# First stage: the context mixed ahead of the value-output product, and key weights split by VectorE and GpSimd

**Profiler page.** One profiled execution on the slowest core, in us unless ns is written; L12 is line 12 of the kernel. 1 busy time (PEld: TensorE's weight loads), 2 busy tenths in 40 slices (PEclk: granted clock), 3 DMA queues, 4 the chain that ended last, 5 costly groups with the idle time before them and its releaser, 6 DMA issues.

```text
span 215.5 us, 5488 instructions; the slowest of 8 cores (214.5 to 215.5 us)
## 1 busy us (share of the span) xinstructions
PE 207.4 (96%) x1405; PEld 186.8 (87%) x1405; DVE 159.3 (74%) x378; ACT 144.5 (67%) x305; POOL 135.0 (63%) x207
## 2 busy tenths in 40 slices
PE   6989999899999999999999899999999999989995
PEld 5968877699899999999898688999999989978884
DVE  1555567989999878778935868999999968874452
ACT  3577685578788766686836637669888768665350
POOL 1046669959998675739850686158988966629200
PEclk9999999999999999999999999999999999999999
DMA  5986992476676454534300047744662061200000
GB/s 95 291 266 186 289 325 72 134 187 201 160 209 157 148 157 121 151 109 126 117 2 3 2 37 237 238 126 115 156 149 99 3 158 38 100 0 3 0 3 24
DMA packets 11757, 26.91 MB, mean 125 GB/s; under 512 B 1456, under 2 KB 6336, under 8 KB 11728
## 3 DMA queue, kind: packets, MB, share of 16 engines
q1 hardware_dynamic: 11728, 26.57, 43.4%
HBM read 26.42 MB, written 0.15 MB: 123 GB/s over the span
## 4 chain that ended last, share of the span: by engine, by line
PE 88%; DMA 4%; issue 2%; DVE 2%; ACT 2%; SPq 1%; DVEq 0%; ACTq 0%
PE cmix_ps L1089 22%; PE scores_ps L957 18%; PE g_ps L957 8%; PE q_bank L957 7%; PE pT_ps L1062 7%; PE x_ps L1100 7%; PE pT_ps L957 5%; DMA raw_vo<-weights 4%; PE cmix_ps L957 4%; PE q_bank L983 2%; PE pT_ps L1070 2%; PE x_ps L957 2%; PE q_bank L1176 2%; PE pT_ps L1298 1%; PE pT_ps L1157 1%
## 5 line engine op out<-in xcount | busy, mean ns | idle before, releaser
L365 POOL TENSOR_TENSOR w_kq_parts<-raw_kq,w_kq_parts 128x256 fp32r<-128x256 f32 x72 | 51.1, 740 | 20.8 <-ACT w_kq_parts L459 18.9
L365 POOL TENSOR_TENSOR w_vo_parts<-raw_vo,w_vo_parts 128x256 fp32r<-128x256 f32 x72 | 51.1, 744 | 9.4 <-ACT w_vo_parts L459 9.4
L1089 PE MATMUL cmix_ps<-probsT,c_parts 128*128 128x256 f32 x384 | 49.8, 285 | 0.4 <-ACT probsT L502 0.4
L1089 PEld LDWEIGHTS cmix_ps<-probsT,c_parts 128*128 128x128 f32 x384 | 47.5, 191 | 0.9 <-issue 0.6
L487 ACT ACTIVATE cT_raw<-scores_ps,softmax_stats 128x512 f32<-128x512 f32 x33 | 22.7, 691 | 9.4 <-DVE softmax_stats L721 8.4
L712 DVE TENSOR_REDUCE softmax_stats<-scores_ps 128x1 f32<-128x512 f32 x33 | 22.4, 680 | 2.4 <-PE scores_ps L957 2.3
L502 ACT ACTIVATE probsT<-pT_ps 128x512 fp32r<-128x512 f32 (+1 forms) x34 | 18.0, 583 | 8.2 <-PE pT_ps L1062 7.8
L745 DVE TENSOR_TENSOR probsT<-pT_ps,probsT 128x512 fp32r<-128x512 f32 (+1 forms) x34 | 21.3, 666 | 2.7 <-ACT probsT L502 2.0
L737 DVE TENSOR_SCALAR cT_raw<-cT_raw,softmax_stats 128x512 f32<-128x512 f32 x32 | 19.4, 641 | 1.7
L459 ACT ACTIVATE w_kq_parts<-raw_kq 128x1024 fp32r<-128x1024 f32 x18 | 19.1, 1062 | 2.1 <-DMA raw_kq<-weights 1.2
L379 POOL TENSOR_TENSOR bias_products<-q_rows,pair_rows_sb 128x256 f32<-128x256 f32 x16 | 12.6, 789 | 10.2 <-DVE q_rows L688 10.2
(11 more groups left out here) (170 smaller groups left out, 407.0 us busy)
## 6 DMA issues: line engine op xcount, KB each, us to landing
raw_vo<-weights SPq DMA_DIRECT2D x19, 512.0 KB, 4.3
raw_kq<-weights SPq DMA_DIRECT2D x18, 512.0 KB, 5.8
pair_rows_sb<-query_rows SPq DMA_DIRECT2D x16, 128.0 KB, 4.2
pair_rows_sb<-key_shift_rows SPq DMA_DIRECT2D x16, 128.0 KB, 5.3
raw_kq<-first_weights SPq DMA_DIRECT2D x2, 256.0 KB, 4.5
cT_raw<-cT SPq DMA_DIRECT2D x1, 512.0 KB, 6.4
c_raw<-c_rows SPq DMA_DIRECT2D x1, 512.0 KB, 5.5
pair_rows_sb<-up_bias_row SPq DMA_DIRECT2D x1, 512.0 KB, 5.5
```

The costliest lines, as they stand in the source:

```text
L365: ins = nc.gpsimd.tensor_tensor(wS[half][:, s, LO, at], raw[half][:, n % RAW_SLOTS, at], wS[half][:, s, HI, at].bitcast(F32), ALU.subtract)
L1089: ins = nc.tensor.matmul(cmix_ps[:, j], cS[:, s, c, j * P:(j + 1) * P], probsT[:, part, c], start=(c == 0 and (part, s) == (HI, LO)), stop ...
```

**Starting point.**

| | us |
|---|---|
| time, median of 3 runs | 218.28 (218.02 to 234.7) |
| time of the profiled execution | 217.02 |
| span of its slowest core | 215.5 |
| TensorE busy in the span | 207.4 (96%) |
| VectorE busy | 159.3 (74%) |
| ScalarE busy | 144.5 (67%) |
| GpSimd busy | 135.0 (63%) |
| TensorE in the chain that ended last | 88% |

**Computes.**

```python
# stage 0
q, k, v = h_english @ w_q.T, h_lojban @ w_k.T, h_lojban @ w_v.T
probs = softmax(q @ k.T / sqrt(256))
x = h_english + alpha * ((probs @ v) @ w_o.T)
# twice, with its own weights
h = layer_norm(x, scale, offset)
qh, kh, vh = (h @ wq + bq), (kv_in @ wk + bk), (kv_in @ wv + bv)   # 16 heads of 128
kh, vh = concatenate([kh, bias_k]), concatenate([vh, bias_v])      # one more row
x = x + (softmax(qh @ kh.T / sqrt(128)) @ vh) @ wo + bo
# once
x = x + gelu(layer_norm(x) @ w_fc1 + b_fc1) @ w_fc2 + b_fc2
```

**Patch.** Stage 0 multiplies in another order: the probabilities mix the context rows first (`first_mix`, 16 matmuls), and the result is multiplied by `vo` (`first_out`, 6 matmuls). The high context part times the two parts of the probabilities is one matmul of 256 columns; its two halves are added by a ScalarE copy and a VectorE addition. The context rows are loaded earlier, their high part is copied by VectorE, and the low part is made half by GpSimd and half by VectorE. For the halves "kq" of pairs 1 to 4, VectorE makes the low part of the keys' columns and GpSimd only that of the queries' columns, and `keys` waits for the former alone. One fewer head of keys stands ahead of the queries of pair 1, and one more behind them; ScalarE's splits of the first two "vo" halves come later.

```diff
-KEY_BANKS = ((S1, S0, G, C, S1, S0, G, C, X, G), (Q, G, Q, S0, S1, G, C, S0, G, C, X, G))
+KEY_BANKS = ((S1, S0, G, C, S1, X, G, C, X, G), (Q, G, Q, S0, S1, G, C, S0, G, C, X, G))
-ROW_KEYS, QUERY_KEYS, LATE_KEYS = ((3,), (6, 7)), ((4, 5), ()), ((6,), (8,))
+ROW_KEYS, QUERY_KEYS, LATE_KEYS, SHIFT_KEYS = ((3,), (6, 7)), ((), ()), ((4, 5), (8,)), ((6, 7), (9,))
+FIRST_PAIRS = 4
+KEYS_BEHIND_LN = (5, 4)
...
             load_half(1, 0)
+            sp.dma_start(c_raw[:], c_dram).then_inc(d_c, 16)
             load_half(2, 0)
...
             sp.dma_start(vecs[:], vec_dram).then_inc(d_vecs, 16)
-            sp.dma_start(c_raw[:], c_dram).then_inc(d_c, 16)
...
+            pool.wait_ge(c_in_hi, 1)
+            nc.gpsimd.tensor_tensor(cS[:, LO, 0:TC // 2], c_rows[:, 0:TC // 2], cS[:, HI, 0:TC // 2].bitcast(F32), ALU.subtract).then_inc(c_in_lo, 1)
             for n in range(1, 4):
-                split_lo(n, 0)
+                split_lo(n, 0, LO_PIECES // 2)
...
+            def first_mix_parts_hi():
+                act.wait_ge(first_mix_done, 1)
+                nc.scalar.activation(last_v_add, x_ps[:, :, 1], ACT.Copy).then_inc(first_half_ready, 1)
+                act.wait_ge(first_sum_ready, 1)
+                nc.scalar.activation(first_mixS[:, HI], x_ps[:, :, 0], ACT.Copy).then_inc(first_mix_hi, 1)
...
+            probsT_hi(0)
             split_hi(2, 0)
-            probsT_hi(0)
-            for j in range(2):
-                context_outputs_hi(j)
+            keys_hi(0, 0)
             split_hi(3, 0)
-            keys_hi(0, 0)
-            split_hi(4, 0)
+            first_mix_parts_hi()
...
+            first_keys_parts_lo(1)
+            dve.wait_ge(d_c, 16)
+            nc.vector.tensor_copy(cS[:, HI].rearrange("p c d -> p (c d)"), c_raw[:]).then_inc(c_in_hi, 1)
             dve.wait_ge(vo_hi, 1)
             nc.vector.tensor_tensor(voS[:, LO], vo_ps, voS[:, HI].bitcast(F32), ALU.subtract).then_inc(vo_lo, 1)
             for j in range(2):
                 probsT_lo(0, j)
-            for j in range(2):
-                context_outputs_lo(j)
+            dve.wait_ge(c_in_hi, 1)
+            nc.vector.tensor_tensor(cS[:, LO, TC // 2:TC], c_rows[:, TC // 2:TC], cS[:, HI, TC // 2:TC].bitcast(F32), ALU.subtract).then_inc(c_in_lo_dve, 1)
+            first_keys_parts_lo(2)
+            keys_lo(0, 0)
+            first_mix_sum()
...
-            keys_lo(0, 0)
+            first_mix_parts_lo()
+            first_keys_parts_lo(3)
...
-                pe.wait_ge(w_lo[0], n)
+                pe.wait_ge(w_lo[0], n) if n > FIRST_PAIRS else pe.wait_ge(first_keys_lo, n)
...
+            def first_mix():
+
+                pe.wait_ge(c_in_hi, 1)
+                for context_part in (HI, LO):
+                    for c in range(TC):
+                        if c % 2 == 0:
+                            pe.wait_ge(t_lo, c // 2 + 1) if context_part == HI else pe.wait_ge((c_in_lo, c_in_lo_dve)[c // 2], 1)
+                        for j in range(DC):
+                            context = cS[:, context_part, c, j * P:(j + 1) * P]
+                            if context_part == HI:
+                                nc.tensor.matmul(x_ps[:, j], context, probsT[:, 0:2, c, 0], start=(j == 0 and c == 0), stop=False)
+                            else:
+                                ins = nc.tensor.matmul(x_ps[:, j, 0], context, probsT[:, HI, c, 0], start=False, stop=(j == DC - 1 and c == TC - 1))
+                ins.then_inc(first_mix_done, 1)
 
             def first_out():
...
+                pe.wait_ge(vo_lo, 1)
+                pe.wait_ge(first_mix_hi, 1)
+                product(out_ps, [(lambda s, c=c: first_mixS[:, s, c], lambda s, c=c: voS[:, s, c]) for c in range(DC)],
+                        late=0, lo_ready=lambda: pe.wait_ge(first_mix_lo, 1)).then_inc(o_done, 1)
...
             transposes(0)
-            for j in range(2):
-                context_outputs(j)
-            for k in range(2):
-                keys(0, k)
+            keys(0, 0)
+            first_mix()
+            keys(0, 1)
             first_out()
-            for k in range(2, 5):
+            for k in range(2, 4):
                 keys(0, k)
             ln_transposes(0)
-            keys(0, 5)
+            keys(0, 4)
...
```

More of the change, by code:

```diff
@@ L161, in build_program @@
         vo_ps = columns(cmix_ps[:]).rearrange("p (c d) -> p c d", d=D)
-        cvo_ps = [bank.rearrange("p (c d) -> p c d", d=D) for bank in (columns(x_ps[:]), q_bank[:])]
         up_ps = [bank[:, 0:UP_W] for bank in (scores_ps[:, 0], scores_ps[:, 1], columns(g_ps[:]), columns(cmix_ps[:]))]
@@ L177, in build_program @@
         mixS = sb("mixS", [P, 2, 2, QN], F32R)
-        voS, cvoS = cmS[:].rearrange("p s c h q -> p s c (h q)"), kS[:, max(KEY_PAIRS) - 1].rearrange("p s h (c d) -> p s (h c) d", d=D)
+        voS, first_mixS = cmS[:].rearrange("p s c h q -> p s c (h q)"), kS[:, max(KEY_PAIRS) - 1, :, 0, 0:DC * QN].rearrange("p s (c q) -> p s c q", c=DC)
         def pair_columns(parts):
@@ L194, in build_program @@
         q_rows, bias_products = sb("q_rows", [QN, PW]), sb("bias_products", [QN, PW])
+        c_rows = c_raw[:].rearrange("p (c d) -> p c d", d=D)
         probs = cT_raw[:].rearrange("q (h t) -> q h t", h=2)
@@ L235, in build_program @@
         w_hi, w_lo = [sem(f"w_{s}_hi") for s in ("kq", "vo")], [sem(f"w_{s}_lo") for s in ("kq", "vo")]
[L237 to L241, removed]
+        in_hi, cT_hi, c_in_hi, vo0_hi, vo_hi, first_keys_hi, first_half_ready, first_mix_hi, q_hi, g_hi, k_hi, exp_done, eb_done, t_hi, c_hi, v_add_done, x_hi, gelu_done, gelu_hi = (
+            sem(s) for s in ("in_hi", "cT_hi", "c_in_hi", "vo0_hi", "vo_hi", "first_keys_hi", "first_half_ready", "first_mix_hi", "q_hi", "g_hi", "k_hi", "exp_done", "eb_done", "t_hi", "c_hi", "v_add_done", "x_hi", "gelu_done", "gelu_hi"))
+        chain, in_lo, cT_lo, vo_lo, c_in_lo_dve, first_keys_lo, first_sum_ready, first_mix_lo, q_rows_ready, q_lo, g_lo, k_lo, lb_ready, shift_ready, probs_ready, rz_ready, t_lo, c_lo, first_term_ready, mix_ready, x_lo, x_added, stage_bias_used = (
+            sem(s) for s in ("dve_chain", "in_lo", "cT_lo", "vo_lo", "c_in_lo_dve", "first_keys_lo", "first_sum_ready", "first_mix_lo", "q_rows_ready", "q_lo", "g_lo", "k_lo", "lb_ready", "shift_ready", "probs_ready", "rz_ready",
                              "t_lo", "c_lo", "first_term_ready", "mix_ready", "x_lo", "x_added", "stage_bias_used"))
@@ L244, in build_program @@
             sem(s) for s in ("warm_ready", "var_ready", "xn_ready", "h_hi", "h_full_ready", "h_lo", "gelu_hi_dve", "gelu_lo", "result_ready"))
-        q_done, qT_done, vo_done, cvo_done, g_done, k_done, s_done, t_done, bc_done, c_done, x_done, o_done, lnT_done, up_done, geluT_done, down_done = (
-            sem(s) for s in ("q_done", "qT_done", "vo_done", "cvo_done", "g_done", "k_done", "s_done", "t_done", "bc_done", "c_done", "x_done", "o_done",
+        q_done, qT_done, vo_done, first_mix_done, g_done, k_done, s_done, t_done, bc_done, c_done, x_done, o_done, lnT_done, up_done, geluT_done, down_done = (
+            sem(s) for s in ("q_done", "qT_done", "vo_done", "first_mix_done", "g_done", "k_done", "s_done", "t_done", "bc_done", "c_done", "x_done", "o_done",
                              "lnT_done", "up_done", "geluT_done", "down_done"))
@@ L286, in load_half @@
                         sp.wait_ge(w_lo[half], n - RAW_SLOTS)
+                    if half == 0 and RAW_SLOTS < n <= RAW_SLOTS + FIRST_PAIRS:
+                        sp.wait_ge(first_keys_lo, n - RAW_SLOTS)
                 sp.dma_start(raw[half][:, n % RAW_SLOTS], w_dram[n, half]).then_inc(d_raw[half][n % RAW_SLOTS], 16)
@@ L357, in _, with split_lo @@
             pool.wait_ge(consts_ready, 1)
-            def split_lo(n, half):
+            def split_lo(n, half, first=0):
                 pool.wait_ge(w_hi[half], n)
                 s = n % SLOTS[half]
-                for piece in range(LO_PIECES):
+                for piece in range(first, LO_PIECES):
                     at = slice(piece * HALF // LO_PIECES, (piece + 1) * HALF // LO_PIECES)
@@ L383, in spread_weights @@
                 pool.wait_ge(rz_ready, n)
-                pool.wait_ge(bc_done, n - 1) if n > 1 else pool.wait_ge(c_in_lo, 1)
+                pool.wait_ge(bc_done, n - 1) if n > 1 else pool.wait_ge(c_in_lo_dve, 1)
                 for h in range(2):
@@ L400, in _ @@
             ln_rstd(0)
-            split_lo(4, 0)
+            split_lo(4, 0, LO_PIECES // 2)
             for l in range(LAYERS):
@@ L404, in _ @@
                 if l == 0:
+                    bias_products_of(n0)
                     split_lo(n0 - 1 + AHEAD[0], 0)
[L406 to L409, removed]
                     bias_products_of(n0 + 1)
@@ L533, in normalized_hi, with first_keys_parts_hi @@
                     nc.scalar.activation(hT[:, HI, c], lnT_ps[c], ACT.Identity, bias=ln_vec(k, 1, c), scale=ln_vec(k, 0, c)).then_inc(h_hi, 1)
-            def context_outputs_hi(j):
```

(70 more changed lines are left out.)

**Estimate beforehand.** TensorE was taken to bound the kernel from 20 us on; about 2.0 us less matmul work, less 0.3 us for new waits against the filled gap, gave 1.7 us and 216.6 us, with a range of 215.2 to 218.3 us.

**Outcome.** The edit saved 1.0% of the run time.

The changed kernel took 215.59 us (median of 4 runs, 215.28 to 216.34) beside 218.71 us for the kernel before; the ratio of the two is 0.9898, with a 95% interval of 0.9867 to 0.9929. Timed once more, beside the first three experiments, it took 215.33 us against 217.32 us, ratio 0.9881 (0.9823 to 0.9939). Some executions of either kernel were slowed by a lower granted clock; they are in the medians but not in the ratios, so a gain is read from the ratio. It is about 1.0 to 1.2%, some 2.2 to 2.6 us.

A forecast was written before the change was run, and what follows sets the result against it.

The forecast's parts named there:

- TensorE bounds the kernel from 20 us on: TensorE, busy 10.00 of 10, 11.09 of 12, 17.91 of 18 us: matmul time cut from the first stage reaches the end.
- The size of the saving: First stage on TensorE: matmuls of 3.25 and 1.60 us removed, 2.8 us added, about 2.0 us less work.
- new waits and the filled gap about cancel, less 0.3 us: TensorE: waits brought by the change about equal the idle time filled before pair 1's softmax, with a 0.3 us loss.
- nearly covered: First stage: the round from mix through sum to output product is hidden by one head of keys, about 1.5 us.
- The net of 1.7 us: Whole kernel: 2.0 us of saved matmuls less 0.3 us of loss gives a gain of 1.7 us.
- The forecast of 216.6 us: Time of the whole changed kernel, with 0.90 chance of lying within 2%.
- VectorE takes some 4 us more: VectorE: added key and context splits, a wider copy and two additions, less two remainders, make some 4 us more.
- The copy of the context, estimated at 1.3 us: VectorE: the copy twice as wide was estimated at 1.3 us.
- two subtractions of 128x512, taken at 0.69 us: VectorE: the four key splits of 128x512 it takes over were priced at 0.69 us each.
- neither sets TensorE's pace between 20 and 30 us: GpSimd loses half of four splits and of the context split, ScalarE some copies; neither limits TensorE at 20 to 30 us.
- the 0.9 us that TensorE idled between 30 and 42 us: Pair 1's softmax: a fifth head of keys behind the queries, 1.5 us, should fill part of TensorE's 0.9 us idle.

The follow-up runs named there:

- the first three experiments: Three runs from the changed kernel: shared split given back to GpSimd, 220.49 us; old product order, 217.43 us; six heads of keys ahead of pair 1's queries, 216.95 us.

**Why the prediction was right.**

The main cause: mixing the context first takes 2.0 us of matmuls off TensorE in a stretch where nothing hides them. The old order held it for 4.68 us, the new one for 2.67 us. With only the old product order put back (and with it the context's later load and splits), and the two other parts kept (the split of the key weights shared by VectorE and GpSimd, and the one head of keys moved behind pair 1's queries), the kernel took 217.43 us, a ratio of 0.999 (0.995 to 1.003) to the kernel before, where the whole change took 215.33 us in the same comparison. From the value-output product to the queries of pair 3 the kernel before needed 28.7 us, the changed one 26.7 us or less, and the one with the old product 29.0 us.

Point by point:

- That TensorE bounds the kernel from 20 us on, so that matmul time saved there reaches the end: right in the main. TensorE was 17.91 of 18 us busy between 42 and 60 us in both kernels. The stretch up to pair 3's queries became 2.0 us shorter on the slowest core, and the span 1.8 us (215.5 to 213.7 us). Behind those queries every core of the changed kernel needed some 0.5 us more (173.1 to 173.4 us, before 172.5 to 173.0 us), a loss that was not forecast and whose cause stays open.
- The size of the saving, forecast as 2.0 us (4.85 us out, 2.8 us in): 4.68 us out and 2.67 us in, 2.0 us.
- That new waits and the filled gap about cancel, less 0.3 us: within the stretch they cancelled without that loss, and by other terms than were named. Counted from start to start, the first two heads of keys hold TensorE 0.69 us longer (2.75 and 3.44 us); 0.38 us of this is the wait for the mixed context's high part, which had been called nearly covered. From there to pair 3's queries the same matmuls take 0.63 us less (18.79 and 18.16 us). Gone are 0.57 us before pair 1's transposes, 0.29 us before a transpose of query rows and 0.39 us within the queries of pair 1 (1.11 and 0.72 us); new are 0.20 us ahead of the layer norm's transposes and 0.52 us for the keys of pair 4, which were not foreseen.
- The net of 1.7 us: the median span of the eight cores fell by 1.7 us (215.05 to 213.35 us), but this agreement is in part luck, since the loss came behind the stretch and not in it. The timed gain is 2.2 us by the ratio, with an interval of 1.5 to 2.9 us. The forecast of 216.6 us was 1.0 us above the measured 215.59 us; half of that is the gain (2.2 and not 1.7 us), and half is the median of 218.28 us that it started from, where the ratio gives 217.8 us for the kernel before.
- That VectorE takes some 4 us more: it took 3.7 us more (159.3 to 163.0 us), of terms that were mis-sized both ways. The copy of the context, estimated at 1.3 us, took 0.69 us; two subtractions of 128x512, taken at 0.69 us, took 1.20 and 1.22 us, each beside a busy GpSimd (a third, at 21.62 us, took 0.68 us beside one, and a piece of GpSimd's took 1.19 us instead). The Trainium skill ("VectorE: DVE Perf Modes", Mode 2×_2P) says that a float32 copy within SBUF can read one tensor over both ports and yield two results a cycle, and that a subtraction of two tensors can't; the trace agrees, with 0.69 us for a copy of 1,024 columns and 0.69 us for an undisturbed subtraction of 512. The page "GPSIMD Engine Reference" of the Trainium skill (its specifications) says that GpSimd shares its SBUF interfaces with VectorE; that fits the 1.2 us, but no run here isolates it.
- The step that failed is "GpSimd loses half of four splits ..., but neither sets TensorE's pace between 20 and 30 us", which gave the shared split no price. In the kernel before that was so; in the new order it is not, because the first head of keys now comes right behind the transposes. With the split given back whole to GpSimd, TensorE waited 1.8 us for it on the slowest core, then another 1.9 us at pair 4's keys, where GpSimd's pieces ended only 0.4 us before TensorE went on, and the kernel took 220.49 us (ratio 1.0105, 1.0062 to 1.0149). Against the whole change (0.9881) the shared split is worth 0.0224 of the time, about 4.9 us. With the old product order the shared split and the moved key together were worth nothing (0.999); no run has the split alone in that order.
- Most of that price is the clock. Four cores kept it and ended at 215.3 to 215.8 us, some 2 us above the changed kernel; that is what the waits themselves cost. On the other four the granted clock fell from 1.00 (2.4 GHz) to 0.50 (1.2 GHz) for some us behind a wait, and the slowest ended at 219.0 us. The length of the wait did not decide it: at pair 4's keys the four that kept their clock waited 1.90 to 1.97 us and the four that lost it there 1.88 to 1.92 us. The Trainium skill ("TensorE: Matmul & The Clock Gate", What's actually happening) calls the half rate the default state, which activity releases; the trace agrees on the cores that lost it, where the clock fell behind idle time and came back with the work. In the changed kernel no wait between 14 and 43 us is above 0.56 us on any core of the profiled execution, and the clock stayed at 1.00 there.
- The key moved back was given the 0.9 us that TensorE idled between 30 and 42 us to fill, in part. It does that (0.57 us of it stood before pair 1's transposes), but that is the smaller part: with six heads of keys ahead of pair 1's queries again the kernel took 216.95 us, 1.6 us more, of which 1.1 us is TensorE waiting longer for pair 4's keys and 0.57 us the old idle time. ScalarE made pair 4's high part behind the layer norm's copies there, and on no core did it wait for the load. Splitting pair 4 ahead of those copies helped on one core, where the weights had landed by 25.5 us (the wait fell to 0.43 us, and the span was 213.7 us). On the other seven ScalarE waited 0.74 to 1.88 us for the load, the layer norm stood behind it, and the worst span was 217.7 us.

So the three parts don't add: the new product order alone took 219.28 us (ratio 1.0059, 1.0034 to 1.0085), the two other parts alone 217.43 us, and all three 215.33 us. Two things stay open: where the half microsecond behind pair 3's queries goes, and why the load of pair 4 lands at times that differ by some 2 us between cores, since no run here changed the queue's order alone.

**What to carry to other kernels.**

When matmuls are taken out of a stage that TensorE bounds, the saving is there in full only if the operands of what now comes earlier are ready earlier as well: price each helper's work against the new moment at which it is needed, not against its share of busy time before. Count a new wait of more than a microsecond on TensorE at more than its length, since the clock may fall behind it, as it did here on some cores behind 1.3 to 2.6 us. An idle gap that a moved piece of work fills may be another than the one that it was moved for; look which operand of the work that would stand there lands last, on several cores.

**What the runs showed of the hardware that was not expected.**

- A wait of TensorE of 1.3 to 2.6 us (with smaller gaps beside it) was followed on some cores by a granted clock down to 0.50 over a few us, and on others of the same execution by none. Behind waits of 1.88 to 1.97 us four of eight cores lost the clock and four kept it; behind 1.46 to 1.52 us, with six heads of keys put back ahead, all eight kept it; with pair 4 split earlier the two that lost it had waited 1.30 and 1.48 us, and again 0.44 and 0.43 us shortly after. Spans were 215.3 to 219.0 us in one kernel and 213.7 to 217.7 us in another.
- A subtraction of 128x512 on VectorE took 0.69 us with GpSimd idle. Beside a busy GpSimd two took 1.20 and 1.22 us, and one took 0.68 us while GpSimd's own piece of 128x256 took 1.19 us instead of 0.74 us. So either engine may be the one that is held up.
- A 512 KB load of weights, with rows of 128 KB and other loads around it, took 8.2 us from issue to landing on one core of the changed kernel (19.34 to 27.55 us) and 7.7 us on one core of the kernel before (16.95 to 24.65 us), where another core had the same load in use 5.9 us after its issue (17.09 to 23.02 us).
